# Relational graph layer: 16 relations summed one by one, or 8 basis coefficients looked up per edge

**Profiler page.** One profiled execution on the slowest core, in us unless ns is written; L12 is line 12 of the kernel. 1 busy time (PEld: TensorE's weight loads), 2 busy tenths in 40 slices (PEclk: granted clock), 3 DMA queues, 4 the chain that ended last, 5 costly groups with the idle time before them and its releaser, 6 DMA issues.

```text
span 2115.6 us, 33329 instructions
## 1 busy us (share of the span) xinstructions
PE 1705.8 (81%) x7409; PEld 1466.4 (69%) x7409; DVE 1240.9 (59%) x3737; ACT 367.5 (17%) x617; POOL 1579.9 (75%) x1681
## 2 busy tenths in 40 slices
PE   1499999988888878888888888888887878888886
PEld 0378787866677766777767776666776667766676
DVE  6666666655555565555555555555555555555553
ACT  6322222111111111111111111111111111111110
POOL 7777777777777777777777777777777777777774
PEclk9999999988888878888888888888888888888887
DMA  8622222222222222222222222222222222222221
GB/s 221 193 60 61 61 59 63 59 60 60 60 61 58 58 58 61 60 58 59 60 60 60 59 59 60 60 60 60 58 60 60 60 60 59 58 60 61 60 60 35
DMA packets 100575, 140.45 MB, mean 66 GB/s; under 512 B 37327, under 2 KB 72425, under 8 KB 99024
## 3 DMA queue, kind: packets, MB, share of 16 engines
q0 software_dynamic: 53216, 109.04, 20.1%
q1 hardware_dynamic: 47344, 31.25, 5.0%
HBM read 126.54 MB, written 13.68 MB: 66 GB/s over the span
## 4 chain that ended last, share of the span: by engine, by line
POOL 39%; PE 26%; issue 20%; DMA 7%; DVE 4%; DVEq 3%; ACT 1%; POOLq 0%; ACTq 0%
POOL G L418 36%; PE mix L807 13%; PE prod L829 13%; DMA G<-h_table,idx 7%; POOL X_early L397 3%; DVE agg L678 2%; DVE onehot L656 2%; DVEq L668 1%; ACT idx L545 1%; DVEq L678 0%; DVEq L676 0%; POOLq L424 0%; ACTq L545 0%; DMA src_i<-in_src_dram 0%; DVEq L656 0%
## 5 line engine op out<-in xcount | busy, mean ns | idle before, releaser
L418 POOL DMA_INDIRECT G<-h_table,idx x1598 | 1513.0, 947 | 488.8 <-issue 457.8
L829 PE MATMUL prod<-onehot,G 128*128 128x208 f32 x3322 | 1074.8, 413 | 343.7 <-DVE agg L678 170.4
L678 DVE TENSOR_TENSOR agg<-prod,agg 128x208 f32 x1661 | 620.1, 373 | 821.8 <-PE prod L829 755.4
L829 PEld LDWEIGHTS prod<-onehot,G 128*128 128x128 f32 x3322 | 598.3, 224 | 575.8 <-DVE onehot L656 389.3
L807 PEld LDWEIGHTS mix<-W,agg 128*128 128x128 f32 x3552 | 878.7, 312 | 5.4
L807 PE MATMUL mix<-W,agg 128*128 128x128 f32 x3552 | 874.0, 376 | 0.0
L656 DVE TENSOR_SCALAR onehot<-keys_iota,key_t 128x208 f32<-128x208 f32 x1661 | 697.1, 420 | 0.2
L545 ACT ACTIVATE idx<-src_t 128x8 int32 (+1 forms) x220 | 45.7, 208 | 1275.0 <-PE prod L829 1274.9
L527 ACT ACTIVATE agg<-zeros 128x2256 f32<-128x2256 f32 x109 | 226.2, 2075 | 0.0
L522 ACT ACTIVATE out_sb<-mix 128x128 f32<-128x128 f32 x111 | 30.8, 278 | 415.4 <-PE mix L807 415.4
L397 POOL DMA_INDIRECT X_early<-in_x_dram,src_t x63 | 61.6, 977 | 22.3 <-issue 18.9
(11 more groups left out here) (72 smaller groups left out, 99.7 us busy)
## 6 DMA issues: line engine op xcount, KB each, us to landing
G<-h_table,idx POOLq DMA_INDIRECT x1598, 2.5
x_t<-in_x_dram SPq DMA_DIRECT2D x110, 64.0 KB, 1.8
out_dram<-out_sb SPq DMA_DIRECT2D x110, 64.0 KB
xh<-in_x_dram SPq DMA_DIRECT2D x5, 1024.0 KB, 10.8
h_table<-xh SPq DMA_DIRECT2D x5, 1024.0 KB
xh<-in_x_dram SPq DMA_DIRECT2D x1, 1088.0 KB, 20.2
h_table<-xh SPq DMA_DIRECT2D x1, 1088.0 KB
X_early<-in_x_dram,src_t POOLq DMA_INDIRECT x63, 5.8
```

The lines of the kernel that those rows point to most:

```text
L418: pool.indirect_dma_start(G[:, j, :], None, h_dram[:, :], bass.IndirectOffsetOnAxis(ap=idx[:, j:j + 1], axis=0)).then_inc(gathered[j], 16)
L678: dve.tensor_tensor(w, prod[j % AHEAD][:, 0:KEYS], w, ALU.add).then_inc(prod_free, 1)
L829: pe.matmul(prod[j % AHEAD][:, 0:KEYS], G[:, j, :], onehot[:, j % AHEAD, :], start=True, stop=True).then_inc(prod_ready, 1)
```

**Timings so far.**

| | before |
|---|---|
| measured, median of 3 | 2115.77 us |
| profiled execution, its span | 2115.6 us |
| GpSimd (POOL) busy | 1579.9 us, 75% |
| TensorE matmul (PE) busy | 1705.8 us, 81% |
| TensorE weight load (PEld) busy | 1466.4 us, 69% |
| VectorE (DVE) busy | 1240.9 us, 59% |
| ScalarE (ACT) busy | 367.5 us, 17% |
| the 16 DMA engines, GpSimd's queue / the others' queue | 20.1% / 5.0% |
| chain that ended last | POOL 39%, PE 26%, issue 20%, DMA 7%, DVE 4% |

**Reference program.**

```python
h = jnp.maximum(_layernorm(x, axis=-1), 0.0)
W = jnp.einsum('rb,bio->rio', w_comp, weight)      # 16 relations from 8 bases
h_r = jnp.einsum('ni,rio->rno', h, W)
msg = h_r[etypes, src]
x = x + jax.ops.segment_sum(msg, dst, num_segments=N_NODES) + h_bias
```

**Modification.** The sums are kept per basis and not per relation: a one-hot column set of 13 nodes x 8 bases = 104 columns, whose entries are the coefficients `w_comp[type, basis]` of the edge. The coefficients of a group are looked up on TensorE: SyncE loads the types of 8 tiles at a time, each type repeated over 16 partitions; VectorE compares them with the partition's relation; two matmuls by a block matrix of `w_comp` leave 15 x 8 coefficients per edge row in PSUM; the one-hot instruction multiplies by them. The mix takes 8 basis matrices as they are loaded, so the 16 relation matrices are no longer built, and the key of node and type that was formed for all edges at the start is now the node alone.

```diff
-    KEYS = SPAN * R
+    KEYS = SPAN * B
...
-        keys_iota = sb("keys_iota", [P, SPAN, R + 1])
+        keys_iota = sb("keys_iota", [P, SPAN, B])
...
+        def load_types(eng, g, par):
+
+            for half in range(2):
+                edges = etype[bass.ds((g * TG + half * HALF) * P, HALF * P)].rearrange("(j e) -> j e", e=P)
+                eng.dma_start(types[:, par, half, :],
+                              edges[:, None, :].to_broadcast([HALF, R, P])).then_inc(types_in[par], 16)
...
-            edge_loads(sp, etype, typ_i, typ_in)
...
-            for q in range(Q):
-                rows = slice(q * B, (q + 1) * B)
-                sp.dma_start(wt[rows, :, :], weight[:, :, q * DQ:(q + 1) * DQ]).then_inc(w_in, 16)
-                sp.dma_start(wc_q[rows, q, :], w_comp.rearrange("r b -> b r"), allow_slow_non_contiguous=True
-                              ).then_inc(w_in, 16)
+            for j in range(HALF):
+                sp.dma_start(comp[j * R:(j + 1) * R, j, :], w_comp[:, :]).then_inc(comp_in, 16)
+            for g in range(2):
+                load_types(sp, g, g)
+            sp.dma_start(W[:, :, :], weight.rearrange("b i o -> i b o")).then_inc(w_in, 16)
...
-            link(dve.tensor_tensor(rel[:, :, :], dst_i[:, :, :], dst_i[:, :, 0:1].to_broadcast([P, BLOCKS, P]),
-                                   ALU.subtract))
-            dve.wait_ge(typ_in, 48)
-            dve.wait_ge(turned, len(batches()))
-            dve.scalar_tensor_tensor(out=key[:, :, :], in0=rel[:, :, :], scalar=float(R), in1=typ_i[:, :, :],
-                                     op0=ALU.mult, op1=ALU.add).then_inc(key_ready, 1)
+            dve.tensor_tensor(rel[:, :, :], dst_i[:, :, :], dst_i[:, :, 0:1].to_broadcast([P, BLOCKS, P]),
+                              ALU.subtract).then_inc(key_ready, 1)
...
-            def make_onehot(t, slot):
-                dve.tensor_scalar(onehot[:, slot, :], keys_iota[:, :, 0:R], key_t[:, bass.ds(t, 1)], None,
-                                  ALU.is_equal).then_inc(onehot_ready, 1)
+            def compare_types(par):
+
+                dve.tensor_scalar(type_hot[:, :, :], types[:, par, :, :], rel_of[:, :], None, ALU.is_equal
+                                  ).then_inc(types_hot, 1)
+
+            def make_onehot(t, slot, par, j):
+
+                weights = coef[par][:, j * B:(j + 1) * B]
+                dve.scalar_tensor_tensor(out=onehot[:, slot, :].rearrange("p (n b) -> p n b", b=B),
+                                         in0=keys_iota[:, :, :], scalar=key_t[:, bass.ds(t, 1)],
+                                         in1=weights[:, None, :].to_broadcast([P, SPAN, B]),
+                                         op0=ALU.is_equal, op1=ALU.mult).then_inc(onehot_ready, 1)
...
+                    if j == TYPES_AT and ahead:
+                        dve.wait_ge(types_in[1 - par], types_count)
+                        dve.wait_ge(coef_ready, g + 1)
+                        compare_types(1 - par)
...
+            def look_up(par):
+
+                for half in range(2):
+                    last = pe.matmul(coef[par][:, half * HALF * B:(half + 1) * HALF * B], type_hot[:, half, :],
+                                     comp[:, :, :].rearrange("p j b -> p (j b)"), start=True, stop=True)
+                last.then_inc(coef_ready, 1)
...
-                terms = ["x", "bias"] + list(range(R)) if x_first else list(range(R)) + ["bias", "x"]
+                terms = ["x", "bias"] + list(range(B)) if x_first else list(range(B)) + ["bias", "x"]
...
+                    if j == COEF_AT and nxt is not None:
+                        pe.wait_ge(types_hot, g + 2)
+                        look_up(nxt)
```

More of the change, by code:

```diff
@@ L38, in gnn_kernel @@
     SPAN = 13
-    KEYS = SPAN * R
+    KEYS = SPAN * B
+    HALF = P // R
+    TYPES_AT, COEF_AT = 5, 8
     WIN = P + SPAN
@@ L104, in gnn_kernel @@
         nxt_i = sb("nxt_i", [P, BLOCKS, P], I32)
-        typ_i = sb("typ_i", [P, BLOCKS, P], I32)
+        gen_i = sb("gen_i", [P, 4], I32)
         rel = sb("rel", [P, BLOCKS, P])
@@ L121, in gnn_kernel @@
         ident = sb("ident", [P, P])
-        keys_iota = sb("keys_iota", [P, SPAN, R + 1])
[L123 to L127, removed]
+        keys_iota = sb("keys_iota", [P, SPAN, B])
+        zeros = sb("zeros", [P, B])
+        part_i = sb("part_i", [P, 1], I32)
+        rel_i = sb("rel_i", [P, 1], I32)
+        rel_of = sb("rel_of", [P, 1])
+        W = sb("W", [P, B, D])
+        comp = sb("comp", [P, HALF, B])
+        types = sb("types", [P, 2, 2, P], I32)
+        type_hot = sb("type_hot", [P, 2, P])
         bias_bc = sb("bias_bc", [P, D])
@@ L133, in gnn_kernel @@
         onehot = sb("onehot", [P, AHEAD, KEYS])
-        agg = sb("agg", [P, 2, WIN, R])
+        agg = sb("agg", [P, 2, WIN, B])
         x_t = sb("x_t", [P, 2, D])
@@ L142, in gnn_kernel @@
         flag_i = sb("flag_i", [1, 1], I32)
-        picked = xh[:, 0:R, :]
-        sums = xh[:, R:2 * R, :]
+        picked = xh[:, 0:B, :]
+        sums = xh[:, R:R + B, :]
+        comp_bc = xh[:, 2 * R + 9, :].rearrange("p (r b) -> p r b", b=B)
+        comp_of = xh[:, 2 * R + 10, :].rearrange("p (r b) -> p r b", b=B)
+        coef_g = xh[:, 2 * R + 11, 0:B]
         same = xh[:, 2 * R, :]
@@ L159, in gnn_kernel @@
         dst_row = dst_i[:, 0, :]
[L160 to L163, removed]
+        dst_col, src_col, typ_col, target = (gen_i[:, i:i + 1] for i in range(4))
         def bank(name):
@@ L170, in gnn_kernel @@
         flag_bank = bank("flag_bank")
-        sum_banks = prod + [flag_bank]
+        sum_banks = prod
         turn = [bank(f"turn{i}") for i in range(2)]
-        w_banks = mix + turn
+        coef = turn
         x_in = [sem(f"x_in{i}") for i in range(TABLE_CH)]
@@ L199, in gnn_kernel @@
         unturned = sem("unturned")
-        w_turned = sem("w_turned")
-        w_ready = sem("w_ready")
+        types_in = [sem("types_in0"), sem("types_in1")]
+        types_hot = sem("types_hot")
+        coef_ready = sem("coef_ready")
+        comp_in = sem("comp_in")
         idx_seen = sem("idx_seen")
@@ L291, in general_tiles, with load_last_types @@
             tile(TILES - 1, TAIL_E)
+        def load_types(eng, g, par):
[3 more added lines that the diff above has]
+                              edges[:, None, :].to_broadcast([HALF, R, P])).then_inc(types_in[par], 16)
+        last_loads = len(range(0, E // P - FULL * TG, HALF)) + 1
+        def load_last_types(eng, par):
+            first = FULL * TG
+            whole = E // P - first
+            for half in range(2):
+                n = min(max(whole - half * HALF, 0), HALF)
+                if n:
+                    a = (first + half * HALF) * P
+                    edges = etype[a:a + n * P].rearrange("(j e) -> j e", e=P)
+                    eng.dma_start(types[0:n * R, par, half, :],
+                                  edges[:, None, :].to_broadcast([n, R, P])).then_inc(types_in[par], 16)
+            half, j = divmod(whole, HALF)
+            eng.dma_start(types[j * R:(j + 1) * R, par, half, 0:TAIL_E],
+                          etype[E - TAIL_E:E].partition_broadcast(R)).then_inc(types_in[par], 16)
         @block.sync
@@ L335, in _, with rows_of_group @@
             sp.wait_ge(rows_in, 32)
-            with sp.Fori(0, FULL // 2) as gg:
+            def rows_of_group(g, par, types_of):
+                base = sp.value_load(base_row[0:1, bass.ds(g, 1)], min_val=0, max_val=N - P)
+                sp.dma_start(x_t[:, par, :], x[bass.ds(base, P), :]).then_inc(xt_in[par], 16)
+                sp.wait_ge(types_hot, g + 1)
+                if types_of is not None:
+                    types_of(sp, par)
+                sp.wait_ge(out_ready, g + 1)
+                sp.dma_start(out[bass.ds(base, P), :], out_sb[:, par, :]).then_inc(out_stored, 16)
+                sp.wait_ge(out_stored, (g + 1) * 16)
+                sp.sem_inc(out_free, 1)
+            with sp.Fori(0, FULL // 2 - 1) as gg:
                 for par in range(2):
                     g = gg * 2 + par
[L339 to L347, removed]
+                    rows_of_group(g, par, lambda eng, p: load_types(eng, g + 2, p))
+            rows_of_group(FULL - 2, 0, load_last_types)
+            rows_of_group(FULL - 1, 1, None)
             with general_path(sp):
@@ L358, in _ @@
                 sp.wait_ge(general_based, 32)
+                sp.dma_start(comp_bc[:, :, :], w_comp.rearrange("r b -> (r b)").partition_broadcast(P)
+                             .rearrange("p (r b) -> p r b", b=B)).then_inc(comp_in, 16)
                 def tile(t, n):
@@ L512, in _ @@
                 relus(c)
-            for k in range(W_BANKS):
-                place_w(k)
             for c in range(TABLE_CH, NORM_CH):
@@ L562, in tile @@
                     act.wait_ge(sums_ready, t + 1)
-                    for k in range(R // 4):
+                    for k in range(B // 4):
                         last = act.activation(sums[:, 4 * k:4 * k + 4, 0:n],
```

(69 more changed lines are left out.)

39 lines of the change are left out of this document (16 added, 23 removed).

**Estimate beforehand.** GpSimd's 1598 gathers, 1.25 us each, were taken to bound the kernel. The terms gave 2115.8 - 3.6 - 0.3 - 1.1 = 2110.8 us; with about 1 us counted against for delayed gathers, it predicted 2111.5 us, range 2105 to 2121.

**Effect.** The edit hardly moved the run time (-0.35%).

The changed kernel takes 2108.01 us (median of 7 runs, 2107.85 to 2108.84); the kernel before takes 2115.03 us (7 runs, 2113.08 to 2119.68). The ratio is 0.9965 with a 95% interval of 0.9954 to 0.9976: 7.0 us faster. The forecast was 2111.5 us. The spread shrank too, from 6.6 us to 1.0 us.

A forecast was written before the change was run, and what follows sets the result against it.

The forecast's parts named there:

- The bound: Whole kernel: GpSimd's 1598 gathers, 1.25 us each, set the time from the first microseconds to the last gather.
- off the path: Main loop: work taken from TensorE and VectorE between first and last gather was claimed to save no time.
- the last mix: Kernel end, unhidden: 16 of 32 mix instructions go, at 0.223 us each, saving 3.6 us.
- the narrower last product and add: Kernel end: fewer columns in the final product and add were claimed to save perhaps 0.3 us.
- a slower clock: Kernel end: if less-used TensorE is clocked slower, only the saving of the final mix shrinks; no size given.
- next to nothing is a wait for another engine: Idle time before GpSimd's gathers, 488.8 us: nearly all claimed to be issue, hardly any waiting on other engines.
- Both engines already keep up with 1.25 us per tile: Main loop: TensorE and VectorE were claimed to match the gathers' pace already, so relieving them gains nothing there.
- the key formed from two large tensors: Kernel start: this VectorE operation of 1.89 us goes; the gather beside it was 1.1 us late, so 1.1 us saved.
- The rival: Main loop: 110 compares, with some multiplying one-hots, each delay a gather 0.11 us or more: 12 us upwards, 2123 us; slower 0.15.
- held gathers: Main loop: gathers delayed beside VectorE's dense compares of 256 types per group, counted as about 1 us lost.

**Why the prediction was right in its bound and its range, and short of the gain by some 3 us.**

**The bound was read rightly.** The prediction said that GpSimd's gathers, one per 1.25 us, set the time from the first microseconds to the last, and that halving the work of TensorE and VectorE inside the loop is off the path. The two engines lost 295 and 300 us of busy time; the kernel lost 7.0 of its 2115 us (ratio 0.9965, interval 0.9954 to 0.9976).

**The largest cause is the shorter last mix, which nothing hides: some 3 of the 7.0 us. The other 4 come from the start.** The prediction put 16 instructions x 0.223 us = 3.6 us on the last mix, and 0.3 us on the narrower last product and add. From the last gather's start to the end of the span the two profiles of the kernel before have 25.45 and 25.33 us and the changed kernel has 22.33: 3.0 to 3.1 us. With the old length of that mix put back into the changed kernel, and nothing else, the kernel took 2112.2 us against 2108.0, with neither spreading over 1 us; 4.0 of these 4.2 us stand at the end of its profile. With the last mix alone halved in the kernel before, this stretch fell to 21.8 us in the profile, but the median moved only from 2116.2 to 2115.9 us (ratio 0.9990, interval 0.9977 to 1.0003), because the start of that kernel varies by more than the end gives.

The end gave 3.0 to 3.1 us and not 3.9. The relation terms went from 7.15 to 3.90 us, 3.25 and not 3.6: half of the instructions alone, over the wide window, took 3.66 us, and the changed kernel's 16 take 0.24 us more. The prediction had said that a slower clock would shrink this term, and the granted clock of that stretch did fall from 1.00 to 0.77 of 2.4 GHz: it was 0.50 up to 2090 us and 1.00 from 2091 us on, the levels of 1.2 and 2.4 GHz. In these windows (columns: busy time and count of PE, PEld, DVE, ACT, POOL, granted clock, DMA share, GB/s), the kernel before and then the changed one:

```profile
2094.00:2103.00 9.00, 8.08 (x42) 7.89 (x40) 0.70 (x3) 0.56 (x2) 0.00 (x0) 1.00 0.04 10
```

```profile
2088.50:2093.00 4.50, 4.25 (x19) 4.06 (x18) 0.40 (x3) 0.21 (x1) 0.00 (x0) 0.77 0.00 0
```

But the clock is not what made them longer. From 2091 us on, at 1.00, the changed kernel's instructions still start every 0.238 us, where those of the kernel before start every 0.218 at the same clock. And in the kernel before with all mixes halved, whose window keeps 16 sums per node, the 16 instructions took 3.70 us at a granted clock of 0.79, against the 3.66 us at 1.00 with the last mix alone halved. What is longer in the changed kernel is the weight load of the window, 0.336 us in place of 0.312; it takes every 8th sum of the window where it took every 16th. That this step is the reason is not tested. The narrower last product and add gave nothing that can be seen: from the last gather's start to the first relation term it is 4.82 us before and 4.84 after.

**The step that failed: "next to nothing is a wait for another engine".** It was read from a sum in which 457.8 of the 488.8 us of GpSimd's idle time are issue gaps. In that one profile the lateness behind refills is indeed only 1.4 us, in three gathers; but the prediction did not look at single late gathers, nor at what the first gather waits for, and it allowed the start 1.1 us where it gave some 4. Three things stood there, and the change removes all three.

First, the building of the 16 relation matrices was on the path at the start, and only in some executions. Its coefficients come by transposed loads, which held SyncE's queue; here are the four of the kernel before in its second profile and the store of the table behind them, then what stands there in the changed kernel, and then the two plain loads of basis matrices in the kernel before without the build:

```profile
19.57 17.51 SPq L317 DMA_DIRECT2D wc_q<-in_L_gnn_w_comp_dram  x1
...
37.86 4.65 SPq L317 DMA_DIRECT2D wc_q<-in_L_gnn_w_comp_dram  x1
...
43.26 5.45 SPq L317 DMA_DIRECT2D wc_q<-in_L_gnn_w_comp_dram  x1
...
49.45 6.11 SPq L317 DMA_DIRECT2D wc_q<-in_L_gnn_w_comp_dram  x1
...
66.94 5.88 SPq L333 DMA_DIRECT2D h_table<-xh  x6
```

```profile
14.58 3.88 SPq L342 DMA_DIRECT2D comp<-in_L_gnn_w_comp_dram  x8
18.51 9.20 SPq L301 DMA_DIRECT2D types<-in_edge_type_dram  x4
...
45.54 13.31 SPq L360 DMA_DIRECT2D h_table<-xh  x6
```

```profile
19.12 14.63 SPq L315 DMA_DIRECT2D W<-in_L_gnn_weight_dram  x2
```

The table's stores are issued from 45.5 us on in the changed kernel, and not from 66.9, and ScalarE no longer stands still for the coefficients ahead of the roots that VectorE's main loop needs. Without the build the kernel before took 2114.5 us against 2118.1 on the same chip (ratio 0.9985, interval 0.9976 to 0.9995), and its spread fell from 7.2 to 2.5 us; with the build put back, the changed kernel took 2110.1 against 2108.0, its first gather waited 3.73 us for the table, and its spread rose from 1.0 to 3.1 us. The prediction counted the build as gone without asking what waited for it; a single profile in which it happened to be nearly in time did not show it. By these two runs the build costs 2 to 4 us in the median. The upper end may hold something else: gathers at the slower pace of 1.251 us, some 4 us in all, were seen in three of six profiles of kernels with the build and in none of four without it, and no run tells the two apart.

The first of the four coefficient loads stood 17.5 us, but plain loads at that place, right behind those of x, stood 14.63 us too; only the other three, at 4.65 to 6.11 us for 0.5 KB, tell what such a load costs. The Trainium skill, "DMA: Bandwidth & Descriptors", section "Rules for kernel authors", says that a strided last dimension becomes one descriptor per element. The trace agrees: in its first 100 us the kernel before moved 4131 and 4115 packets of 4 bytes in its two profiles and the one without the build 3573, some 550 fewer, where the four loads have 512 elements. The count alone does not make the time: each of the weight loads between them, 1024 packets of 128 bytes, stood 0.66 to 0.73 us.

Second, TensorE was not quite keeping up in the first 21 groups, where three of 15 tiles are gathered ahead and the 12 others take 15.0 us. In the second profile of the kernel before it was busy for 190.7 of 210 us there (105 to 315 us) and for 175.9 of 210 after them (405 to 615 us). In the kernel before two or three refills of the index buffer, copies on ScalarE that wait for TensorE's products, came late there, by 0.4 to 0.5 us each; without the build there were six. With the mix halved as well there were none, and that kernel, still with 208 columns, took 2110.0 us against 2114.97 (ratio 0.9974); with 112 of 208 columns and the whole mix there were none after the first group either. "Both engines already keep up with 1.25 us per tile" held for the loop after them, not for these groups.

Third, the key formed from two large tensors, which the prediction did have, at 1.1 us. The kernel with wide columns, no build and half the mix has its first gather at 90.55 us and the changed kernel at 88.99, 1.6 us apart, with the gather beside that operation late by 1.1 to 1.4 us in the profiles: about right.

**The rival did not come.** The strongest way to the other side was 12 us and more, if the compares and the multiplying one-hots held up gathers by 0.11 us each. Of the 1598 gathers beside them only one took longer than 1.04 us, and the first to the last gather take 1995.0 us with them and 1995.1 without them. The operations that do hold a gather, then as now, are the few of 1.89 us with two large inputs in SBUF. The Trainium skill, "GPSIMD Engine Reference", section "Specifications", says that GpSimd shares its SBUF interfaces with VectorE and meets contention with VectorE's instructions in a 2-port mode or with two SBUF inputs; the trace agrees, with 2.06 us for the gather beside such an operation where 0.95 is usual, no such lengthening beside 1661 one-hots that read one tensor from SBUF and one from PSUM, and 0.94 us for gathers beside reductions of 1.89 us over one large tensor.

**The sum as it came out.** 3.0 to 3.1 us at the end, 2.1 for the build by putting it back, 0.9 to 1.4 for the late refills in the two profiles of the kernel before, and 1.1 to 1.6 for the key: 7.1 to 8.2 for a measured 7.0. The terms need not add up, since where the first gather waits for the table the early gathers ahead of it have time to spare. The look-up costs too little to be seen. The forecast's own sum, 2110.8 and about 1 us for held gathers, makes 2111.8, and it named 2111.5. The kernel got faster by 0.35% (interval 0.24 to 0.46%), just past the 0.3% within which the forecast had it with a chance of 0.60; that and 0.25 on faster leaned too far to no change for a kernel whose start had not been followed wait by wait. What stays open is why the same program issues gathers at 944 ns in one execution and 947 in another, and why the instructions of the narrower mix are slower at the same clock.

**What to carry to other kernels.**

When one engine's queue sets the time from start to end, price a change only by what it takes from the two ends and from the few single instances that come late; list the gaps of that engine that are longer than the usual one, one by one, since a sum of idle time hides them. A spread of several microseconds between runs is itself a finding: something at the start is a race, here small transposed loads whose landing decides when three other engines begin. Put such loads behind those that feed the bound engine, or load the data in the layout in which it lies.

**What the runs showed of the hardware that was not expected.**

The same program's indirect gathers had a median of 944 ns in one execution and of 947 in another, from the first gather to the last and with the early gathers alike (mean start to start, without the few held up, 1.2498 and 1.2515 us); over 1600 gathers that is 4 us of the 9.2 between the first profile of this kernel and that of the changed one, and the two executions differ by no edit. Comparing two single profiles would have put it down to the change.

A gather that started during a VectorE operation with two large inputs in SBUF ended 0.81 to 0.88 us after that operation's end, in every profile, however late in the operation it had started. So one operation of 1.89 us made a gather late by anything from 0.55 to 1.66 us.

Three transposed loads of 0.5 KB stood 4.65, 5.45 and 6.11 us in SyncE's queue, each about as long as the six stores of about 1 MB each behind them (5.88 us together).

With TensorE's busy share down from 81% to 67% the granted clock over the whole execution was 0.66 where the kernel before showed 0.86 and 0.85 in its two profiles. In the unhidden last mix that cost next to nothing: 16 instructions over the wide window took 3.70 us at 0.79 and 3.66 at 1.00. Over the narrow window they took 3.90 us, with the same 0.24 us from start to start at either level of the clock.
